# RWKV mixing with a coupled feed-forward: the prefix's share of the numerator made as one exponential instead of a scan

## The diff under test

The share is a product of exponentials, so its logarithm is a sum: the decay times the number of tokens, less the running maximum `O` at the token, less the clipped exponent of `ex[STATE_Y]`, plus the maximum that stood before the tile. GpSimd makes the first three terms in three passes, ScalarE adds the last as a bias and takes the exponential. The scan `PW` and the product with `ex[STATE_Y]` on VectorE go. For this the clipped exponents of `STATE_Y` are made ahead of `TOKEN_W`'s, and their exponential is taken after GpSimd has read them. `p_share` gets a buffer of its own, the one of `PW`.

```diff
--- before.py
+++ after.py
@@ -152,11 +152,11 @@
 
         ex = [flat(xn_stage[:, i, :, :]) for i in range(2)] + [mixed[:, i, :, :] for i in range(2)]
         STATE_W, TOKEN_W, STATE_Y, TOKEN_Y = range(4)
-        O, PN, Q, PW = range(4)
-        scans = [prev_v[:, i, :, :] for i in range(4)]
+        O, PN, Q = range(3)
+        scans = [prev_v[:, i, :, :] for i in range(3)]
         rel, b2v, num = [prev_v[:, 4 + i, :, 0:TN] for i in range(3)]
         bv = kv[:, 0, :, :]
-        p_share = rel
+        p_share = prev_v[:, 3, :, 0:TN]
         den = flat(x_all[:, 1, :, :])
         rec = den
         y = num
@@ -259,7 +259,9 @@
         s_b2v = sem("b2v_done")
         s_q = sem("q_scanned")
         s_p = sem("p_scanned")
-        s_pw = sem("p_weight_scanned")
+        s_tw = sem("decay_by_token_ready")
+        s_log = sem("p_share_log_steps_done")
+        s_cut = sem("y_exponents_cut")
         s_aq = sem("aq_done")
         s_ap = sem("ap_done")
         s_den = sem("den_done")
@@ -416,6 +418,24 @@
                 pool.wait_ge(s_vhigh, n - SPLIT + 1)
                 G.tensor_tensor(low_v(n), mixed_v(n), high_v(n).bitcast(F32), ALU.subtract).then_inc(s_vlow, 1)
 
+            def decay_by_token():
+                pool.wait_ge(s_dist, 16)
+                pool.wait_ge(s_vmix, M * 4)
+                pool.wait_ge(s_negdecay, 1)
+                for m in range(M):
+                    G.tensor_scalar(p_share[:, m, :], distance, float(TN - 1), decay[:, m:m + 1], ALU.add, ALU.mult
+                                    ).then_inc(s_tw, 1)
+
+            def less_maximum():
+                pool.wait_ge(s_tw, M)
+                pool.wait_ge(s_o, M)
+                G.tensor_tensor(p_share, p_share, scans[O][:, :, 0:TN], ALU.subtract).then_inc(s_log, 1)
+
+            def less_cut():
+                pool.wait_ge(s_log, 1)
+                pool.wait_ge(s_cut, M)
+                G.tensor_tensor(p_share, p_share, ex[STATE_Y], ALU.subtract).then_inc(s_log, 1)
+
             pool.wait_ge(s_vec, 16)
             G.tensor_scalar(one_minus[:, :], vecs[:, K_MIX:K_MIX + 2 * M], -1.0, 1.0, ALU.mult, ALU.add
                             ).then_inc(s_omix, 1)
@@ -439,6 +459,7 @@
             layer_norm(5)
             layer_norm(6)
             layer_norm(7)
+            decay_by_token()
             pool.wait_ge(s_rscale, M)
             G.tensor_tensor(d_own, d_own, xt_own[:, :, 0:TN], ALU.add).then_inc(s_radd, 1)
             pool.wait_ge(s_wvhigh, 1)
@@ -446,6 +467,8 @@
                             ).then_inc(s_wvlow, 1)
             for n in range(SPLIT, NT):
                 low_part(n)
+            less_maximum()
+            less_cut()
 
         @block.scalar
         def _(act):
@@ -530,6 +553,25 @@
                                  ).then_inc(s_relu, 1)
                 act.wait_ge(s_relu, M * (i + 1))
                 S.activation(ex[kind], ex[kind], ACT.Exp, scale=-1.0).then_inc(s_ex, 1)
+
+            def cut_exponents(kind, sign, start):
+                act.wait_ge(s_rel, 1)
+                for m in range(M):
+                    S.activation(ex[kind][:, m, :], rel[:, m, :], ACT.Relu, scale=sign, bias=start[:, m:m + 1]
+                                 ).then_inc(s_cut, 1)
+
+            def y_exps(i, kind):
+                act.wait_ge(s_cut, M * (i + 1))
+                if kind == STATE_Y:
+                    act.wait_ge(s_log, 2)
+                S.activation(ex[kind], ex[kind], ACT.Exp, scale=-1.0).then_inc(s_ex, 1)
+
+            def prefix_share():
+                act.wait_ge(s_log, 2)
+                act.wait_ge(s_init, 1)
+                for m in range(M):
+                    S.activation(p_share[:, m, :], p_share[:, m, :], ACT.Exp, bias=scans[O][:, m, 0:1]
+                                 ).then_inc(s_share, 1)
 
             def global_act(i):
                 act.wait_ge(s_gp, i + 1)
@@ -607,10 +649,13 @@
             scan_weights(0, STATE_W, -1.0, decay_pos)
             act.wait_ge(s_merge, 4)
             S.activation(cand_exp[:, :, :], cand_rel[:, :, :], ACT.Exp).then_inc(s_mexp, 1)
+            cut_exponents(STATE_Y, -1.0, vecs[:, FIRST:FIRST + M])
             scan_weights(1, TOKEN_W, 1.0, decay)
             exponentials(7)
-            scan_weights(2, STATE_Y, -1.0, vecs[:, FIRST:FIRST + M])
-            scan_weights(3, TOKEN_Y, 1.0, neg_first)
+            y_exps(0, STATE_Y)
+            prefix_share()
+            cut_exponents(TOKEN_Y, 1.0, neg_first)
+            y_exps(1, TOKEN_Y)
 
             S.preload_act_table(ACT.Gelu)
             gelu1(1)
@@ -785,7 +830,7 @@
 
             def prefix_y(m):
                 dve.wait_ge(s_pp, m + 1)
-                dve.wait_ge(s_share, m + 2)
+                dve.wait_ge(s_share, M + m + 1)
                 dve.wait_ge(s_loc, 1)
                 V.scalar_tensor_tensor(out=y[:, m, :], in0=p_share[:, m, :], scalar=p_prefix[:, m:m + 1],
                                        in1=num[:, m, :], op0=ALU.mult, op1=ALU.add).then_inc(s_y, 1)
@@ -816,15 +861,6 @@
 
             def scan_starts():
                 V.memset(scans[PN][:, :, 0:1], 0.0).then_inc(s_start, 1)
-                V.memset(scans[PW][:, :, 0:1], 1.0).then_inc(s_start, 1)
-
-            def scan_p_weight():
-                dve.wait_ge(s_ex, 1)
-                dve.wait_ge(s_start, 2)
-                for m in range(M):
-                    V.tensor_tensor_scan(scans[PW][:, m, 1:1 + TN], ex[STATE_W][:, m, :],
-                                         scans[PN][:, m, 0:1].to_broadcast([P, TN]), scans[PW][:, m, 0:1],
-                                         ALU.mult, ALU.add).then_inc(s_pw, 1)
 
             def token_values():
                 dve.wait_ge(s_kv, 2 * M)
@@ -837,6 +873,7 @@
                 V.tensor_tensor(bv, ex[TOKEN_Y], kv[:, 1, :, :], ALU.mult).then_inc(s_bv, 1)
 
             def scan_p():
+                dve.wait_ge(s_start, 1)
                 dve.wait_ge(s_b2v, 1)
                 for m in range(M):
                     V.tensor_tensor_scan(scans[PN][:, m, 1:1 + TN], ex[STATE_W][:, m, :], b2v[:, m, :],
@@ -849,11 +886,6 @@
                 dve.wait_ge(s_bv, 1)
                 V.tensor_tensor(num, num, bv, ALU.add).then_inc(s_num, 1)
 
-            def prefix_share():
-                dve.wait_ge(s_pw, M)
-                dve.wait_ge(s_relu, 4 * M)
-                V.tensor_tensor(p_share, ex[STATE_Y], scans[PW][:, :, 0:TN], ALU.mult).then_inc(s_share, 1)
-
             def r_over_den():
                 dve.wait_ge(s_rec, 1)
                 dve.wait_ge(s_rt, M)
@@ -864,7 +896,7 @@
                 dve.wait_ge(s_rr, 1)
                 dve.wait_ge(s_num, 1)
                 V.tensor_tensor(num, num, rec[:, :, :], ALU.mult).then_inc(s_loc, 1)
-                dve.wait_ge(s_share, 1)
+                dve.wait_ge(s_share, M)
                 for m in range(M):
                     V.tensor_tensor(p_share[:, m, :], p_share[:, m, :], rec[:, m, :], ALU.mult).then_inc(s_share, 1)
 
@@ -932,7 +964,6 @@
             update(0)
             weighted_v(2)
             weighted_v(3)
-            scan_p_weight()
             weighted_v(4, (0,))
             token_values()
             weighted_v(4, (1,))
@@ -945,7 +976,6 @@
             denominator()
             turn(1)
             update(1)
-            prefix_share()
             local_numerator()
             weighted_v(6, (0,))
             r_over_den()
```

## The computation

```python
w = -exp(time_decay);  u = time_first
def step((p, q, o), (kt, vt)):
    no = maximum(o, u + kt)
    A, B = exp(o - no), exp(u + kt - no)
    y = (A * p + B * vt) / (A * q + B)
    no2 = maximum(w + o, kt)
    A2, B2 = exp(w + o - no2), exp(kt - no2)
    return (A2 * p + B2 * vt, A2 * q + B2, no2), y
...
s = (sigmoid(r) * y) @ Wo
# out = xn, then three times: out = out + coupling(out, global) * twist(out)
# coupling: a net of four layers with Gelu, global: a net of the mean over tokens
return x + s * silu(out)
```

## Baseline

| | |
|---|---|
| time, median of 3 runs (range) | 112.91 us (112.33 to 124.44) |
| the profiled execution: time, span of its slowest core | 112.67 us, 110.9 us |
| spans of the eight cores | 108.2 to 110.9 us |
| granted clock of TensorE, mean of each core | 0.986 to 0.998 |
| busy: TensorE, VectorE, ScalarE, GpSimd | 99.0, 94.2, 73.5, 36.1 us |
| chain that ended last: VectorE, TensorE, ScalarE, issue, DMA | 31%, 30%, 23%, 7%, 6% |

### Its profile

How to read it: one execution, slowest core, us unless ns; L and a number is a source line. 1 busy time by engine, 2 the same in 40 slices (tenths; PEclk the granted TensorE clock), 3 DMA queues, 4 the chain that set the end, 5 groups by cost and what they waited for, 6 DMA issues and landing times.

```text
span 110.9 us, 1262 instructions; the slowest of 8 cores (108.2 to 110.9 us)
## 1 busy us (share of the span) xinstructions
PE 99.0 (89%) x326; PEld 50.9 (46%) x326; DVE 94.2 (85%) x236; ACT 73.5 (66%) x127; POOL 36.1 (33%) x67
## 2 busy tenths in 40 slices
PE   3986999979999997979999999999999999998800
PEld 3976554343454534346444454444344554643200
DVE  0159899999957999999697999999999489999990
ACT  4104959577756679499979479999922499635620
POOL 3022533989988094935688000000000000000000
PEclk9999999999999999999999999999999999999998
DMA  1979999950000000000000000000000005000013
GB/s 20 187 231 310 323 303 369 334 186 0 6 0 6 0 0 0 0 0 0 0 0 0 3 0 0 6 0 0 0 0 0 0 0 185 4 0 0 0 46 143
DMA packets 3190, 7.38 MB, mean 67 GB/s; under 512 B 480, under 2 KB 752, under 8 KB 3184
## 3 DMA queue, kind: packets, MB, share of 16 engines
q1 hardware_dynamic: 3008, 7.28, 20.8%
q10 hardware_dynamic: 176, 0.04, 0.2%
HBM read 6.79 MB, written 0.52 MB: 66 GB/s over the span
## 4 chain that ended last, share of the span: by engine, by line
DVE 31%; PE 30%; ACT 23%; issue 7%; DMA 6%; SPq 0%; DVEq 0%; ACTq 0%
PE ps L1041 12%; DMA x_all<-x 6%; DVE mixed L703 5%; DVE x_all L706 5%; DVE stats L661 4%; PE ps L1072 4%; PE ps L997 4%; PE ps L1015 3%; DVE weight L730 2%; DVE mixed L687 2%; ACT mixed L529 2%; ACT xn_stage L529 2%; ACT weight L514 2%; DVE xn_stage L675 2%; ACT xn_stage L532 2%
## 5 line engine op out<-in xcount | busy, mean ns | idle before, releaser
L1041 PE MATMUL ps<-mixed,w_kvr 128*128 128x512 f32 x56 | 25.0, 592 | 0.0
L1072 PE MATMUL ps<-x_all,w_kvr 128*128 128x512 f32 x40 | 18.4, 599 | 0.0
L661 DVE BATCH_NORM_STATS2 stats<-x_all 128x6 f32<-128x256 f32 x32 | 11.3, 411 | 6.5 <-DMA x_all<-x 6.5
L1041 PEld LDWEIGHTS ps<-mixed,w_kvr 128*128 128x128 f32 x56 | 10.2, 190 | 11.0 <-issue 10.0
L477 ACT ACTIVATE prev_v<-ps,one_minus 128x512 f32<-128x512 f32 x14 | 9.6, 688 | 6.4 <-PE ps L997 6.3
L412 POOL TENSOR_SCALAR xn_stage<-x_all,neg_mean,rstd 128x256 f32<-128x256 f32 x24 | 13.4, 571 | 1.0 <-issue 1.0
L703 DVE SCALAR_TENSOR_TENSOR mixed<-ps,vecs,weight 128x512 f32<-128x512 f32 x14 | 10.4, 741 | 2.1 <-ACT weight L479 2.1
L997 PE MATMUL ps<-ident,xn_stage 128*128 128x128 f32 x64 | 9.2, 277 | 3.0 <-DVE x_all L706 1.6
L1072 PEld LDWEIGHTS ps<-x_all,w_kvr 128*128 128x128 f32 x40 | 7.4, 190 | 8.2 <-issue 8.1
L997 PEld LDWEIGHTS ps<-ident,xn_stage 128*128 128x128 f32 x64 | 7.1, 141 | 8.2 <-issue 4.9
L722 DVE CUSTOM_DVE_ANT_0 weight<-ps,far 128x512 f32<-128x512 f32 x14 | 9.2, 682 | 1.8 <-PE ps L1041 1.8
(11 more groups left out here) (153 smaller groups left out, 173.0 us busy)
## 6 DMA issues: line engine op xcount, KB each, us to landing
x_all<-x SPq DMA_DIRECT2D x7, 512.0 KB, 11.1
x_all<-x SPq DMA_DIRECT2D x2, 256.0 KB, 5.3
x_all<-x_own_t SPq DMA_DIRECT2D x1, 512.0 KB, 3.4
out<-h SPq DMA_DIRECT2D x2, 256.0 KB, 2.1
w_c<-cn_w_p SPq DMA_DIRECT2D x1, 256.0 KB, 7.9
w_kvr<-wk_p SPq DMA_DIRECT2D x1, 256.0 KB, 8.3
w_kvr<-wv_p SPq DMA_DIRECT2D x1, 256.0 KB, 9.6
r_tanh<-distance_in SPq DMA_DIRECT2D x1, 256.0 KB, 10.6
```

Of the source, the lines that this page charges most:

```text
L661: V.bn_stats(stats[:, n, k, :], raw(n, k)).then_inc(s_stat, 1)
L1041: last = mm(ps[:, k_pair(n) + m, :], w_kvr[:, 0, k, columns], mixed[:, ring(n, 0), k, :], start=(k == 0), stop=(k == M - 1))
L1072: last = mm(bank, w_kvr[:, 1, k, columns], mixed_v(n)[:, k, :], start=(k == 0), stop=(k == M - 1))
```

## Measured

New time over old: 1.0081, so slower.

| | kernel before | changed kernel |
|---|---|---|
| median of 9 runs | 112.64 us | 113.86 us |
| lowest | 112.16 us | 112.93 us |
| profiled execution's span | 110.9 us | 111.2 us |
| VectorE, ScalarE, GpSimd busy | 94.2, 73.5, 36.1 us | 91.6, 74.8, 42.4 us |

The ratio after to before is 1.0081, with a 95% interval of 1.0053 to 1.0109: the changed kernel is 0.9 us slower (0.0081 x 112.6), between 0.6 and 1.2 us. (The medians of the table hold disturbed runs of 124 to 126 us, two of nine before and four of nine after; without them the medians are 112.38 and 113.37 us, and the ratio leaves them out.) The forecast was 113.8 us; that the table's 113.86 us lies on it is chance, and 113.37 is the number to hold against it.

What follows compares the result with a forecast made beforehand. ScalarE was taken to bound 65 to 81 us: its added 1.27 us, less at most 0.16 us, gave 1.1 to 1.27 us over about 112.6 us, likeliest 113.8 us, about 1% slower. Range 112.8 to 115.0 us.

Steps and rivals of the forecast that it cites:

- ScalarE is the bound from 65 to 81 us: Second cycle's first Gelu, at 79.49 us, waits for ScalarE's unbroken run and Gelu table load, not for its matmul input.
- The cost is 1.27 us, and moving the clipping adds nothing: On ScalarE, two added activations of 512 elements cost 1.27 us; making the clipped exponents earlier costs nothing.
- The chain carries the delay to the end, less 0.16 us at most: Coupling network passes on the Gelu's 1.27 us delay; last factor was 0.16 us early, so 1.1 to 1.27 us remains.
- VectorE's first saving only lengthens its wait for the second cycle's factor: The two scans removed from VectorE, 2.46 us, lie before its 1.82 us wait for ScalarE's factor and only lengthen it.
- GpSimd's passes, about 2.2 us each, are done in time: GpSimd, idle from 61 us, makes three 1,024-element passes; ScalarE's 3.7 us of other work should let the second subtraction finish.
- The rival by which GpSimd would be nearly twice as slow and hold ScalarE: GpSimd's subtractions take nearly twice as long beside busy VectorE, ScalarE waits, time 115.5 us; slower by over 2%: chance 0.09.

## Afterwards

### Why the prediction was right

The main cause: ScalarE got two exponentials of 512 elements, 1.23 us, in a stretch where it has no pause and from which the second coupling cycle starts. The 3.7 us that the change took from VectorE gave 0.13 us back at the end. The changed kernel took 1.0081 of the time before (1.0053 to 1.0109). With these two exponentials alone left out of it, it took 0.9993 (0.9964 to 1.0023). With two exponentials of 512 elements alone put into the kernel before, it took 1.0155 (1.0111 to 1.0200); the trace shows 1.18 us of this, a ratio of 1.0105, and the rest is open.

- *ScalarE is the bound from 65 to 81 us.* Shown: the first Gelu of the second cycle starts directly after the table load, before as after, and moved from 15.18 to 16.30 us behind the last step of the global net. Its input from TensorE, which the rows cited for it don't show, was complete 1.35 us ahead of it before (78.14 and 79.49 us). On "ScalarE: Activation LUTs", section "What ACT_TABLE_LOAD costs", the Trainium skill gives an activation with a bias by pointer about 280 ns and 0.833 ns for each element, with some 93 ns overlapped between neighbours; by that page two of 512 elements are estimated at 1.23 us, and the trace agrees (75.03 to 76.26 us).
- *The cost is 1.27 us, and moving the clipping adds nothing.* This term was mis-sized. The pair occupies 1.23 us from start to start, not the 1.27 from the start of the first to the end of the second, and the moved clipping does not only add nothing: with its Exp no longer right behind it, ScalarE's wait for its own Relu, 0.12 us, is gone. With the clipping moved and the two exponentials left out, the Gelu came 0.14 us sooner than before. The net is 1.12 us at the Gelu and 1.14 at the last factor.
- *The chain carries the delay to the end, less 0.16 us at most.* Shown: the last product with the factor starts 1.02 us later. Before, the factor was there at 102.61 us and VectorE came to the product at 102.77; in the changed kernel VectorE stands ready and starts 0.03 us after the factor. That 0.13 us is what VectorE's relief paid back. The forecast said 1.1 to 1.27, a little over what the trace shows, since it started from 1.27 and not from 1.14; in the time, 1.2 us were forecast and 0.9 measured (0.6 to 1.2).
- *VectorE's first saving only lengthens its wait for the second cycle's factor.* This step failed, without harm to the sum: the saving was worthless, but it never reached that wait. With VectorE's work left out of the kernel before and nothing put in its place, the wait for the factor stayed at 1.82 us; VectorE waited earlier, 0.99 and 1.36 us, for TensorE's products of v, which takes up 2.35 of the 2.46 us. In the changed kernel these waits are 0.42 and 1.36 us, and 0.57 us more went into a product that GpSimd's pass held up. That the wait for the factor grew to 2.14 us is the work of the late Gelu: with two exponentials put into the kernel before and all of VectorE's work left in it, it is 2.12. With VectorE's work alone left out, the time was 1.0013 of before (0.9982 to 1.0043), and the last product started 0.12 us sooner: a free removal of 3.7 us of VectorE's work gains nothing that can be measured.
- *GpSimd's passes, about 2.2 us each, are done in time.* They took 1.36, 2.97 and 2.00 us. The last ended 1.5 us before ScalarE's exponential overwrote its input. The rival by which GpSimd would be nearly twice as slow and hold ScalarE did not come about: one subtraction did take 2.97 us, but long before it was asked for, and with all passes left out of the changed kernel it still took 1.0116 of before (1.0080 to 1.0152), with the last product within 0.05 us of its place. The 115.5 us given for that rival have no sum: by the forecast's own terms a second subtraction of 4.4 us against 3.7 us of other work would cost 0.7 us.

### What to carry to other kernels

Before work is moved off a busy engine, ask which engine the next stage waits for: here VectorE was 85% busy and ScalarE 66%, but over the stretch in question ScalarE ran without a gap in front of a table load that the next cycle had to wait for. Taking 3.7 us from the busier engine gained nothing, and 1.2 us put on the other one appeared almost whole in the time. The reverse need not hold: before, TensorE ended its products of v at 80.72 us and ScalarE its first pair of Gelus, which TensorE needed next, at 80.76, so less work on ScalarE in this stretch should gain little. With the two exponentials left out of the changed kernel and its better order kept, the Gelu came 0.14 us sooner than before; a larger saving was not run. Such a move is paid for by the start times of what follows on the engine that receives it, not by its busy share.

### What the runs showed of the hardware

GpSimd and VectorE held each other up in two places. The first subtraction on GpSimd, 1,024 elements, took 2.97 us and the second 2.00. The first began at 63.26 us while VectorE's subtraction that makes `rel`, of 1,024 elements from two operands in SBUF, ran from 63.15 to 64.38. VectorE's product that makes `alpha`, a single element in each partition, also from two operands in SBUF, took 0.73 us: it started at 65.51 and ended at 66.24, with the subtraction's end at 66.23. Without GpSimd's passes it took 0.16 us. With the passes kept and only the two exponentials left out, the two durations came again, 2.97 and 0.74 us. No run moves the first subtraction away from VectorE's, so that this overlap makes its 0.97 us is argued from the times; for `alpha` it is shown. VectorE's products with one operand in PSUM, issued between the two, kept their 0.68 to 0.69 us. The Trainium skill has this rule on "SBUF — State Buffer", section "Who interferes with whom": a VectorE instruction with two SBUF inputs contends with a GpSimd instruction that reads SBUF, and whoever issues first holds the ports to its end. The trace agrees: `alpha` waited behind GpSimd's pass, and the times of the first subtraction fit a wait behind VectorE's. Here it cost nothing, since the 0.57 us fell on a step that TensorE did not yet wait for: the state made from it was done at 69.61 us (68.93 + 0.68), and TensorE, busy with products of v, took it up at 73.92, 10.24 us after the last step of the global net, where before it was 10.23.

A switch of ScalarE's table cost 1.31 us from the end of the last Exp (77.61 + 1.06 = 78.67) to the start of the Gelu at 79.98, and nearly all of it is the load's own 1.28 us. On "ScalarE: Activation LUTs", section "What ACT_TABLE_LOAD costs", the Trainium skill gives about 1,283 ns for the load, with which the trace agrees, and 2.66 us for a switch with its drain; the switch measured here is half of that, and the measurement decides. The description of the kernel before puts Gelu and Tanh in different tables, but they need no load between them: in the changed kernel the Tanh at 87.87 us follows three layers of Gelu, and the last load is still the one at 78.69.
